# A graph network layer: another order in the opening, and one more group picked by matmul in iteration 1

## What was changed

In the opening, the node numbers are computed on ScalarE rather than VectorE, and part of VectorE's set-up moves behind the tables. The edge rows of all four groups of iteration 1 (before: two) are loaded ahead of the store of the source numbers, and four weight loads move from ScalarE's queue to SyncE's, behind that store. ScalarE takes the silus of iteration 0 first, and the second and third bf16 piece are made in two parts each. Group 3 is picked from iteration 1 on, group 1 as before from iteration 2.

```diff
 PICKED = (1, 3)
-AHEAD = 2
-OPENING = 2
+AHEAD = 4
+OPENS = {1: 2, 3: 1}
+OPENING = min(OPENS.values())
 AWAY = 4096
...
 SOON = 2
-TURN_AT = 5
+TURN_AT = 9
 XW_AT = 12
...
...
         prep = sem("prep")
-        PREP = 22
-        BASE_COL = 15
+        PREP = 21
+        BASE_COL = 7
+        NODE_P = 4
+        ids_ready = sem("ids_ready")
         PREP_IDENT = 5
...
...
-            return j in PICKED and (not isinstance(i, int) or OPENING <= i < FINAL)
+            return j in PICKED and (not isinstance(i, int) or OPENS[j] <= i < FINAL)
...
...
                 return 16 * sum(gathers(k, j) for k in range(i + 1))
-            return i * (16 * PC) + 16 * (OPENING * GT - (OPENING - 1) * PC)
+            return i * (16 * PC) + 16 * (OPENS[j] * GT - (OPENS[j] - 1) * PC)
...
...
                                  pst[:, t, lo:hi, :]).then_inc(sent, 16)
-            sp.wait_ge(src16_ready, 1)
-            sp.dma_start(src16_d, src16[:, :]).then_inc(src16_out, 16)
+
+            def store_sources():
+
+                sp.wait_ge(src16_ready, 1)
+                sp.dma_start(src16_d, src16[:, :]).then_inc(src16_out, 16)
+
+            def load_rest():
+
+                sp.dma_start(w2T[:, :], W2T).then_inc(wgt_in, 16)
+                sp.dma_start(b2c[:, :], b2).then_inc(wgt_in, 16)
+                sp.dma_start(gamma_bc[:, :], gamma.to_broadcast([P, D])).then_inc(bc_in, 16)
+                sp.dma_start(beta_bc[:, :], beta.to_broadcast([P, D])).then_inc(bc_in, 16)
...
-                if not (isinstance(i, int) and i == OPENING):
+                if isinstance(i, int) and i == OPENING:
+                    sp.wait_ge(src16_out, 16)
+                else:
                     take_waits(sp)
...
...
                     sp.wait_ge(pre_done[j], i)
-                    if j == 0 and is_picked(i, PICKED[0]):
+                    if j == 0 and is_picked(i, PICKED[-1]):
                         load_sources(i)
...
...
             sp.wait_ge(win_in, 16)
-            sp.wait_ge(src16_out, 16)
             sp.wait_ge(flag_ready, 1)
...
             with sp.If(bad_v == 0):
-                run_iterations(sp, body, {1: early_edges})
+                early_edges()
+                store_sources()
+                load_rest()
+                run_iterations(sp, body)
                 block_load(LAST - 1)
...
...
             with sp.Else():
+                load_rest()
+
                 def load_tile(t):
...
...
                                  ACT.Copy, scale=0.0).then_inc(zero_ready, 1)
+            act.wait_ge(prep, NODE_P)
+            nc.scalar.activation(node_ids[:, :, :], iota_f[:, 0:NB].rearrange("p (b a) -> p b a", a=1)
+                                 .to_broadcast([P, NB, P]), ACT.Identity, bias=node_p[:, 0:1],
+                                 scale=float(P)).then_inc(ids_ready, 1)
             act.wait_ge(xT_in[EDGES_AT], 16)
...
...
                                        (wa[:, 0:D], Wg[D:2 * D, :]), (wa[:, D:2 * D], Wt[D:2 * D, :]),
-                                       (vec[0:1, 2 * D:3 * D], bg), (vec[0:1, 3 * D:4 * D], bt),
-                                       (w2T[:, :], W2T), (b2c[:, :], b2)):
+                                       (vec[0:1, 2 * D:3 * D], bg), (vec[0:1, 3 * D:4 * D], bt)):
                     act.dma_start(dst_ap, src_ap).then_inc(wgt_in, 16)
-                act.dma_start(gamma_bc[:, :], gamma.to_broadcast([P, D])).then_inc(bc_in, 16)
-                act.dma_start(beta_bc[:, :], beta.to_broadcast([P, D])).then_inc(bc_in, 16)
...
...
                     for q in range(NQ):
-                        act.wait_ge(pick_ready[q], i - OPENING)
+                        if not (isinstance(i, int) and i <= OPENS[PICKED[q]]):
+                            act.wait_ge(pick_ready[q], i - OPENS[PICKED[q]])
                 nc.scalar.activation(psrcb, srcb[:, :].bitcast(F32), ACT.Copy).then_inc(srcb_kept, 1)
...
...
                 nc.scalar.activation(cnt_use[DE:P, j:j + 1], cnt_win[DE:P, j:j + 1], ACT.Copy).then_inc(cnt_kept, 1)
+
+            def split_rest(k):
+
+                half_of = slice(k * (NB // 2), NB if k else NB // 2)
+                act.wait_ge(rest_ready, k + 1)
+                nc.scalar.activation(parts[:, 1, half_of, :], rest[:, half_of, :], ACT.Copy).then_inc(part_ready[1], 1)
+
+            def first_silus():
+
+                silu(0, 0)
+                silu(0, 1)
+                split_rest(0)
+                silu(0, 2)
+                onehot_T(1, 0)
+                silu(0, 3)
...
...
                         break
-                    if j == 0 and near(i, j, 3) and not first(near(i, j, 3)[0]):
+                    if first(i):
+                        if j == 2:
+                            split_rest(1)
+                        if j in (1, 2):
+                            onehot_T(1, j)
+                        if j == NG - 1:
+                            next_idx(1, 0)
+                            keep_sources(1)
+                        continue
+                    if j == 0 and not (isinstance(i, int) and i == 1):
                         onehot_T(*near(i, j, 3))
...
                         stage_tanh(*in_turn(closed(i, 1)))
-                    if j == 1 and near(i, j, NG) and is_picked(*near(i, j, NG)):
+                    if j == 1 and near(i, CLOSE, NG) and is_picked(*near(i, CLOSE, NG)):
                         keep_sources(near(i, j, NG)[0])
                     silu(i, j)
-                    if first(i) and j < NG - 1:
-                        onehot_T(1, j)
-                    if first(i) and j == NG - 1:
-                        next_idx(1, 0)
-                        act.wait_ge(rest_ready, 2)
-                        nc.scalar.activation(parts[:, 1, :, :], rest, ACT.Copy).then_inc(part_ready[1], 1)
+                    if j == 0 and isinstance(i, int) and i == 1:
+                        onehot_T(1, 3)
+                    if j == 1 and isinstance(i, int) and i == 1:
+                        halve()
                     if j == 0 and closed(i, 1) is not None:
                         stage_xg(*in_turn(closed(i, 1)))
-                    if j > 0 and not first(i) and near(i, j, 3):
+                    if j > 0 and near(i, j, 3):
                         onehot_T(*near(i, j, 3))
...
...
                 load_weights()
-                run_iterations(act, body, {1: halve, 2: keep_fold})
+                first_silus()
+                run_iterations(act, body, {2: keep_fold})
                 act.wait_ge(added, ITERS * NG)
...
...
                     pe.wait_ge(bad_ready, 1)
-                    pe.wait_ge(prep, PREP)
+                    pe.wait_ge(prep, PREP_IDENT)
                     for q in range(NQ):
...
...
-                if isinstance(i, int) and i == OPENING:
-                    for k in range(PIECES):
-                        pe.wait_ge(part_ready[k], 1)
-                pe.wait_ge(pick_ready[PICKED.index(j)], i - (OPENING - 1))
+                if isinstance(i, int) and i <= 2:
+                    pe.wait_ge(part_ready[0], 1)
+                    pe.wait_ge(part_ready[1], 2)
+                    pe.wait_ge(part_ready[2], 1)
+                pe.wait_ge(pick_ready[PICKED.index(j)], i - (OPENS[j] - 1))
                 picked_rows(j, 0, HALF)
...
...
                             for q in range(NQ):
-                                pe.wait_ge(pick_ready[q], i - (OPENING - 1))
+                                pe.wait_ge(pick_ready[q], i - (OPENS[PICKED[q]] - 1))
                         node_agg(*in_turn(closed(i, 1)))
...
...
             with pe.If(bad_v == 0):
-                pe.wait_ge(prep, PREP)
-                pe.wait_ge(pair_ready, 1)
                 pe.wait_ge(pdst_sb, NCH)
...
                     first_products(j)
+                pe.wait_ge(prep, PREP)
+                pe.wait_ge(pair_ready, 1)
                 run_iterations(pe, body)
...
...
                                       [:, :, PICKED[q] * GT + PC]).then_inc(srcf_ready, 1)
-            done(4)
-            nc.vector.tensor_scalar(node_ids[:, :, :], iota_f[:, 0:NB].rearrange("p (b a) -> p b a", a=1)
-                                    .to_broadcast([P, NB, P]), float(P), node_p[:, 0:1], ALU.mult,
+            dve.wait_ge(base_in, 16)
+            nc.vector.tensor_copy(base_f[:, :], base_i[:, :]).then_inc(prep, 1)
+            done(6)
+            nc.vector.tensor_scalar(base_col[:, :], base_f[:, :], -1.0, node_f[:, 0:1], ALU.mult,
                                     ALU.add).then_inc(prep, 1)
-            done(5)
-            nc.vector.tensor_copy(ident16[:, :], ident[:, :]).then_inc(prep, 1)
-            nc.vector.tensor_tensor(pair[:, :], ident[:, 0:WIN], ident[:, WIN:P], ALU.add).then_inc(pair_ready, 1)
-            nc.vector.memset(biasw[:, :], 0.0).then_inc(prep, 1)
-            for s in range(NS):
-                nc.vector.memset(cblk[s][:, :], 0.0).then_inc(prep, 1)
-            done(10)
-            for row in (HI, LO):
```

(49 more changed lines are left out.)

## The program it belongs to

```python
h_src = node_features[src]
h_dst = node_features[dst]
msg_in = jnp.concatenate([h_src, h_dst, edge_features], axis=-1)
messages = jax.nn.silu(msg_in @ W1 + b1) @ W2 + b2
aggregated = jax.ops.segment_sum(messages, dst, num_segments=num_nodes)
count = jax.ops.segment_sum(jnp.ones((dst.shape[0],), messages.dtype), dst, num_segments=num_nodes)
aggregated = aggregated / jnp.clip(count, 1.0)[:, None]
gate_in = jnp.concatenate([node_features, aggregated], axis=-1)
gate = jax.nn.sigmoid(gate_in @ Wg + bg)
transform = jnp.tanh(gate_in @ Wt + bt)
updated = gate * node_features + (1.0 - gate) * transform
normed = layernorm(updated) * gamma + beta
x = layernorm(x + normed)
```

## Where the time went without the edit

| | us |
|---|---|
| median of 3 runs | 495.27 (493.75 to 496.09) |
| profiled execution, its own time | 495.38 |
| span of its profile | 493.6 |
| TensorE busy | 458.0 (93%) |
| VectorE busy | 392.3 (79%) |
| GpSimd busy | 356.0 (72%) |
| ScalarE busy | 305.5 (62%) |

### One profiled run, no edit

The page is one execution under the profiler, slowest core; times in us unless marked ns, Lnnn a source line. Parts: engine busy times, 40 slices in busy tenths (PEclk is TensorE's granted clock), DMA queues, the critical chain, the costliest instruction groups (busy, mean ns, idle before and its releaser), DMA issues.

```text
span 493.6 us, 18839 instructions
## 1 busy us (share of the span) xinstructions
PE 458.0 (93%) x5765; PEld 412.6 (84%) x5765; DVE 392.3 (79%) x1268; ACT 305.5 (62%) x829; POOL 356.0 (72%) x381
## 2 busy tenths in 40 slices
PE   5895799999999999999999999999999999999860
PEld 5784698999898999899999889998989998999730
DVE  8761875978888888888888888888888888888675
ACT  3617775666657666666656666666576666666630
POOL 5776677777777777777777777777777777777731
PEclk9999799999999999999999999999999999999995
DMA  7985334454544454454444444445444443544410
GB/s 233 304 234 152 110 103 133 138 139 119 151 127 141 130 141 135 118 149 138 128 145 127 135 129 139 144 118 150 123 145 131 140 134 118 158 125 128 138 38 17
DMA packets 61097, 67.94 MB, mean 138 GB/s; under 512 B 13846, under 2 KB 41069, under 8 KB 61069
## 3 DMA queue, kind: packets, MB, share of 16 engines
q1 hardware_dynamic: 43821, 39.91, 26.3%
q0 software_dynamic: 11840, 24.27, 18.8%
q10 hardware_dynamic: 5408, 3.42, 2.5%
HBM read 62.66 MB, written 4.89 MB: 137 GB/s over the span
## 4 chain that ended last, share of the span: by engine, by line
PE 85%; DVE 5%; DMA 3%; issue 2%; SPq 1%; POOL 1%; ACT 1%; DVEq 0%; POOLq 0%
PE pre L885 38%; PE pre L868 21%; PE pagg L916 12%; PE pagg L925 3%; PE pnx L840 3%; PE pagg L919 3%; PE pna L858 2%; PE pre L808 1%; DMA src_d<-src 1%; POOL gath L532 1%; DMA lhs<-in_efT 1%; DVE node_ids L1027 1%; ACT parts L714 1%; DVE aggcnt L1014 1%; PE pnx L847 1%
## 5 line engine op out<-in xcount | busy, mean ns | idle before, releaser
L532 POOL DMA_INDIRECT gath<-psrc_d,idx x354 | 336.2, 950 | 112.9 <-issue 99.6
L885 PE MATMUL pre<-parts,pick 128*128 128x128 bf16 x3450 | 207.7, 219 | 0.0
L885 PEld LDWEIGHTS pre<-parts,pick 128*128 128x128 bf16 x3450 | 201.3, 99 | 3.2
L683 ACT ACTIVATE h<-pre 128x512 f32<-128x512 f32 x104 | 61.7, 593 | 95.6 <-DVE pre L1261 73.1
L868 PE MATMUL pre<-win,lhs 128*128 128x128 f32 x800 | 117.1, 290 | 0.6 <-issue 0.6
L1270 DVE TENSOR_TENSOR pick<-pna,node_ids 128x640 bf16<-128x640 uint16 x230 | 99.8, 484 | 3.5 <-ACT pna L675 0.9
L868 PEld LDWEIGHTS pre<-win,lhs 128*128 128x128 f32 x800 | 98.2, 194 | 4.9 <-issue 0.7
L646 ACT ACTIVATE lhs<-dstb,base_col 64x512 f32<-64x512 int32 x104 | 73.4, 706 | 18.7 <-DMA lhs<-in_efT 18.1
L916 PE MATMUL pagg<-h,onehot 128*64 128x128 f32 x832 | 69.3, 288 | 6.0 <-DVE onehot L1254 2.9
L1261 DVE TENSOR_TENSOR pre<-pre,gath 128x512 f32<-128x512 f32 x100 | 63.3, 633 | 12.7 <-issue 8.1
L649 ACT ACTIVATE lhs<-lhs 64x512 f32<-64x512 f32 x104 | 65.2, 627 | 3.3
(11 more groups left out here) (153 smaller groups left out, 384.4 us busy)
## 6 DMA issues: line engine op xcount, KB each, us to landing
dstb<-in_dst_flat SPq DMA_DIRECT2D x100, 128.0 KB
lhs<-in_efT SPq DMA_DIRECT2D x100, 128.0 KB
gath<-psrc_d,idx POOLq DMA_INDIRECT x354
win<-pdst_d SPq DMA_DIRECT2D x100, 32.0 KB
xT_blk<-in_xT SPq DMA_DIRECT2D x25, 64.0 KB
x_all<-in_x SPq DMA_DIRECT2D x25, 64.0 KB
xT_all<-in_xT SPq DMA_DIRECT2D x6, 256.0 KB, 7.2
srcb<-src_d SPq DMA_DIRECT2D x23, 64.0 KB
```

The lines of the kernel that those rows point to most:

```text
L532: nc.gpsimd.indirect_dma_start(out=gath[:, j, c, :], out_offset=None, in_=psrc_d, in_offset=bass.IndirectOffsetOnAxis(ap=idx[:, j, c:c + 1 ...
L683: nc.scalar.activation(h[:, j, :, :], pre[j][:, :].rearrange("p (c f) -> p c f", f=D), ACT.Silu).then_inc(h_ready, 1)
L885: mm = nc.tensor.matmul(pre[j][:, PC * D:(PC + 1) * D], lhsT=pick[PICKED.index(j)][:, b, :], rhs=parts[:, k, b, :], start=False, stop=(b = ...
```

## A guess before measuring

It took GpSimd as the limit, with TensorE nearly balanced. Three shorter waits (0.8 + 1.2 + 2.4 = 4.4 us) and one gather less (1.25 us) sum to 5.7 us, so 489.6 us, range 487.3 to 492.4.

## Measured

Change in run time: +0.38%.

The changed kernel takes 497.13 us (median of 18 runs, 494.37 to 499.71) against 494.69 us before (18 runs beside them): ratio 1.0038, 95% interval 1.002 to 1.0056, about 1.9 us slower by that ratio (the medians lie 2.4 us apart). The profiled execution was the longest of the 18, 499.71 us; its trace shows the mechanism, and its sizes are somewhat above the typical ones.

The account below looks back on a forecast made before the run.

Parts of the forecast that it names:

- GpSimd's waits, 4.4 us: Opening: GpSimd's waits of 1.13, 1.51 and 2.71 us shrink to the normal 0.30, saving 0.8 + 1.2 + 2.4 us.
- The third wait: GpSimd's first gather from the table waits 1.13 us for the stored rows; forecast to shrink to 0.30, saving 0.8 us.
- GpSimd as the limit: Between 74 and 455 us GpSimd's 304 gathers with their issue fill 379 of 381 us, so it can least catch up.
- iteration 1 about 10 us earlier: Opening: early edge fetches, node numbers off VectorE and silus first bring iteration 1 forward about 10 us, shrinking GpSimd's waits.
- its unlikely case: TensorE paces; iteration 1's picks wait for source numbers or third piece, opening stays, 4.5 us added: 499.8 us; slower 0.05.
- They stay off the path: TensorE's 75 more pick matmuls, 4.5 us, are paid from head time, as first picks come forward by more than that.
- The saved gather, 1.25 us: Picking group 3 in iteration 1 removes one GpSimd gather, saving 1.25 us.

## Review

### Why the prediction was wrong

It forecast 489.6 us, by GpSimd's account: three waits of the opening shrink to the usual gap (4.4 us) and one gather is saved (1.25 us), with TensorE's 75 new matmuls paid for by an opening some 10 us earlier. Measured were 497.13 us against 494.69, a ratio of 1.0038.

**The main cause.** Picking group 3 already in iteration 1 costs about 5.4 us, and this outweighs the 3.5 us that the rest of the change (the new order of the opening) brings. With the rest kept and group 3 picked from iteration 2, as before, the ratio was 0.9929 (0.9902 to 0.9956), against 1.0038 with the early pick.

**GpSimd's waits, 4.4 us: right for the part of the change that deserved it.** Without the early pick the two waits for freed buffers, 1.51 and 2.71 us, fell to about the normal gap, and the kernel gained 3.5 us. The third wait, ahead of the first gather from the stored table, stayed (1.13 us before, for the stored rows; 1.29 us in that run, put down to TensorE's turning of the rows of iteration 0). GpSimd as the limit was right too: in that run TensorE came 6.2 us earlier to its first picks, and at the end an addition waited 2.88 us for gathers. That the gain equals the two waits is in part luck: in the traces GpSimd's last gather started 4.5 us earlier and the span was 2.5 us shorter, while TensorE, which had waited at the end, ran at a lower granted clock there (0.66 instead of 1.00 from 466 to 476 us).

**The step that failed: "iteration 1 about 10 us earlier".** The changed kernel's first addition came at 49.19 us, after the 46.26 of before, because a pick in iteration 1 needs the source numbers ahead of that addition. They were stored at 32.98 us and seen as landed at 37.5. Behind that SyncE loaded the numbers and then the windows, so that TensorE stood 3.17 us for the first window and ScalarE, whose sums wait for TensorE, copied the numbers only at 46.37; VectorE, which works in order, compared them ahead of the addition. GpSimd then stood 5.32 us in one piece. The prediction had named this wait, but as part of its unlikely case. With only that store moved ahead of the destination table, and all 75 matmuls kept, the ratio fell to 1.0000 (0.9984 to 1.0016): about 1.9 us. In its trace the first addition came at 45.20 us and GpSimd's wait was 2.22 us; with the same store moved and 73 of the matmuls left out, which come later, it was 46.88 and 3.91 us, at a lower granted clock. Moving only the windows ahead of the numbers gave 1.0031 (1.0011 to 1.0052): the first addition came at 46.23 us, and VectorE had waited 4.25 us for the numbers instead. Even without the early pick the first addition came at 44.54 us, 1.7 us earlier than before and not 10.

**"They stay off the path": the matmuls were not free.** 73 of the 75 left out, with every wait kept, gave 0.9999 (0.9981 to 1.0016), 1.9 us less than the changed kernel; with the numbers stored early they cost 1.2 us by the ratios (1.0000 to 0.9976, intervals that overlap) and 0.7 by the medians. They occupied 3.31 + 2.34 us, and the prediction priced them at 4.5; the first half ran partly at the lower of TensorE's two clocks (0.72 granted from 38 to 50 us, 0.86 from 50 to 62), after the engine had stood 3.17 us for a window and 1.41 us for a one-hot. The Trainium skill's Perfetto Trace Analysis page, section "Identifying the Most-Contended Engine", says that busy time of matmuls is a poor measure of how near TensorE is to its limit. This case agrees: before, TensorE was 100.00 us busy of the 100 from 200 to 300 us, after 99.98, while its iterations took 17.47 and 17.55 us.

**The saved gather, 1.25 us: not found.** Left out with nothing in its place, it changed 492.22 us to 491.81, which the intervals don't separate. They don't exclude 1.25 us either.

**A pace that nobody priced.** In all five kernels with the early pick an iteration of TensorE takes 17.55 us on the average of 20, in the three without it 17.46 to 17.47; over 20 iterations that is about 1.6 us. With the windows first, whose opening is level with the kernel before (first picks at 61.70 and 61.87 us), this is the whole loss in its trace. Leaving out the gather alone kept 17.46 us, so it isn't the number of gathers. Nor is it the work of the 75 matmuls: with 73 of them left out it was 17.55 us too.

**What stays open.** Store and matmuls together give back 3.1 of the 5.4 us. The pace is worth about 1.6 us in the traces; the rest, some 0.7 us, was not isolated, and VectorE's comparisons ahead of the first addition stand there in every run with the early pick. By the intervals a difference of two such ratios is uncertain by about 1.2 us, so this split is rough; the 5.4 us as a whole are clear of it. What sets the pace to 17.55 us was not tried.

### What to carry to other kernels

Work that is moved forward brings its inputs' whole route with it: store, landing, load, copy and compare, and each in-order engine that meets the route on the way. Price it from the time its last input is there, not from the idle time of the engine that does the work. Where two engines are balanced within a per cent, what one saves is capped by the other, and a saving in the opening is to be looked for again at the end. When one change bundles two moves, the run that undoes only one of them tells more than any account.

### What the runs showed that was not expected

A store of 13 KB took 4.48 us (32.98 to 37.45 us in the chain of the changed kernel) before the engine that waited for it could go on; the destination table's stores and eight loads of edges had been issued ahead of it on the same queue. The Trainium skill's DMA: Bandwidth & Descriptors page, section "Anatomy of one DMA — SWDGE (gpsimd) path", puts a fixed cost of about 2 us on a DMA that GpSimd issues, most of it the confirmation that the data landed. This store is SyncE's, so the figure is not one for it, and the measured wait was over twice that; how much of it was the queue ahead, no run here separates.

In the later iterations of the early-pick kernels one gather of 14, always the same one in a kernel, takes 1.01 instead of 0.94 us. GpSimd waits no more than its usual 0.3 us there, so its gathers nearly account for the pace: 13 at 1.248 and one at 1.31 us make 17.53 of the 17.55. But they don't begin it: in all five, TensorE's iterations turn slower between 129 and 136 us, and the series of slow gathers starts at about 174 us or later. With all 75 matmuls, TensorE's weight loads also wait more for VectorE's count rows. One slow gather of the changed kernel, and the waits from 120 to 440 us (total, times, longest), before and after:

```profile
198.05 1.00 POOL L551 DMA_INDIRECT gath<-psrc_d,idx  x1 [0.30 <-issue]
```

```profile
PEld pnx L847 <- DVE cblk L1119: 0.2, 1, 0.2
```

```profile
PEld pnx L891 <- DVE cblk L1163: 3.0, 14, 0.3
```

With 73 of the matmuls left out that wait was only 0.8 us in all, at the same 17.55 us, so it doesn't set the pace.

Before, TensorE's iterations took 17.43 us at first and 17.48 from about 203 us on, which is GpSimd's 14 gathers at 1.248 us; the engines seem to fall into step, though neither is shown waiting for the other. The Trainium skill's SBUF — State Buffer page, section "SBUF: two separate sides", says that GpSimd and VectorE share a port pair, which a GpSimd operation and some of VectorE's take as an exclusive lock; that would let each delay the other, but no run here tests it.
